# Layer norm, similarity and two feed-forward terms on 8 cores: the opening pass is interleaved by tiles of 512 tokens, and the W2 conversions move to one engine

**Profiler page.** How to read it: one execution, slowest core, us unless ns; L and a number is a source line. 1 busy time by engine, 2 the same in 40 slices (tenths; PEclk the granted TensorE clock), 3 DMA queues, 4 the chain that set the end, 5 groups by cost and what they waited for, 6 DMA issues and landing times.

```text
span 1063.2 us, 10237 instructions; the slowest of 8 cores (1052.1 to 1063.2 us)
## 1 busy us (share of the span) xinstructions
PE 775.8 (73%) x3528; PEld 321.3 (30%) x3528; DVE 236.2 (22%) x486; ACT 395.1 (37%) x544; POOL 94.8 (9%) x68
## 2 busy tenths in 40 slices
PE   0260079462479969959969969945599999899997
PEld 0130023121223432433433433312233433434333
DVE  4620133132320130130120223323311211201011
ACT  4654211413877146426127010003466075061430
POOL 0000000000000300210220210000001201302212
PEclk9995579876689989989989979978699998999999
DMA  8988722313520350230240220020330321302202
GB/s 240 284 268 251 254 72 79 108 52 93 184 99 1 119 178 20 100 120 18 100 137 2 100 80 0 1 80 1 119 99 21 119 99 37 123 0 76 83 20 80
DMA packets 33394, 104.10 MB, mean 98 GB/s; under 512 B 4672, under 2 KB 9920, under 8 KB 32832
## 3 DMA queue, kind: packets, MB, share of 16 engines
q1 hardware_dynamic: 28736, 86.67, 25.4%
q0 software_dynamic: 4608, 16.78, 3.9%
HBM read 86.63 MB, written 16.78 MB: 97 GB/s over the span
## 4 chain that ended last, share of the span: by engine, by line
PE 64%; DMA 17%; ACT 6%; DVE 6%; issue 5%; SPq 1%; DVEq 0%; ACTq 0%; POOL 0%; POOLq 0%
PE q L549 12%; PE s L413 12%; PE s L579 11%; PE s L585 11%; PE s L535 5%; PE s L539 5%; DMA xa<-x 4%; DMA xr<-x 3%; DMA crow<-crow 3%; PE s L592 3%; DMA wstage<-U 3%; PE s L516 2%; DMA wstage<-W 2%; DVE xnfm L509 1%; PE q L398 1%
## 5 line engine op out<-in xcount | busy, mean ns | idle before, releaser
L543 ACT ACTIVATE hbf<-s,fb1c 128x512 bf16<-128x512 f32 x256 | 175.3, 687 | 108.4 <-PE s L539 108.1
L549 PE MATMUL q<-hbf,u2sb 128*128 128x512 bf16 x512 | 154.1, 382 | 26.0 <-ACT hbf L543 17.9
L413 PE MATMUL s<-nfm 128*128 128x512 bf16 x640 | 158.4, 401 | 2.3 <-ACT nfm L382 1.2
L579 PE MATMUL s<-w2sb,xnfm 128*128 128x512 bf16 x512 | 126.5, 392 | 0.0
L572 POOL TENSOR_TENSOR wstage<-xr,b2b 128x1024 f32<-128x1024 f32 x32 | 75.4, 2356 | 538.9 <-DMA xr<-x 538.3
L585 PE MATMUL s<-w2sb,nfm 128*128 128x512 bf16 x512 | 123.4, 385 | 0.0
L535 PE MATMUL s<-pfm,v1sb 128*128 128x512 bf16 x256 | 99.5, 389 | 0.6 <-DVE outsb L597 0.6
L539 PE MATMUL s<-pfm,v1sb 128*128 128x512 bf16 x256 | 99.6, 389 | 0.0
L597 DVE TENSOR_TENSOR outsb<-s,wstage 128x512 f32<-128x512 f32 x64 | 44.2, 691 | 218.0 <-PE s L592 129.4
L398 PE MATMUL q<-vjunk,onesel 128*4 128x512 bf16 x48 | 18.9, 395 | 95.9 <-DVE vjunk L421 95.9
L372 PE MATMUL tb<-identbf,ntok 128*128 128x128 bf16 x256 | 29.1, 284 | 81.2 <-ACT ntok L365 52.5
(11 more groups left out here) (83 smaller groups left out, 504.2 us busy)
## 6 DMA issues: line engine op xcount, KB each, us to landing
xr<-x SPq DMA_DIRECT2D x82, 512.0 KB, 4.1
xa<-x SPq DMA_DIRECT2D x34, 512.0 KB, 5.8
out<-outsb POOLq DMA_DIRECT2D x32, 512.0 KB, 3.0
wstage<-W SPq DMA_DIRECT2D x8, 1024.0 KB, 6.3
outsb<-x SPq DMA_DIRECT2D x12, 512.0 KB, 9.4
wstage<-U SPq DMA_DIRECT2D x5, 1024.0 KB, 6.6
wstage<-V SPq DMA_DIRECT2D x5, 1024.0 KB, 6.4
b2b<-b SPq DMA_DIRECT2D x1, 512.0 KB, 6.3
```

What stands on the lines that cost most here:

```text
L413: e.matmul(bank[:, :], nfm[:, dc * 2048 + q * 128: dc * 2048 + (q + 1) * 128], nfm[:, dc * 2048 + kc * 512: dc * 2048 + (kc + 1) * 512], s ...
L543: e.activation(out=hbf[fc % 2][:, :], in_=hb[:, :], func=AFT.Gelu_apprx_tanh, scale=1.0, bias=fb1c[:, fc:fc + 1]),
L549: e.matmul([q0, q1][rc][:, :], u2sb[:, fc * 256 + rc * 128: fc * 256 + (rc + 1) * 128], hbf[fc % 2][:, :], start=(fc == 0), stop=(fc == 31)),
L579: e.matmul(bank[:, :], xf[:, dc * 512 + s_ * 128: dc * 512 + (s_ + 1) * 128], w2sb[:, dc * 1024 + h * 512: dc * 1024 + h * 512 + 512], sta ...
```

**Timings so far.**

| | before |
|---|---|
| time, median of 3 runs | 1076.23 us (1062.19 to 1163.28) |
| the profiled execution | 1064.7 us |
| its span | 1063.2 us |
| spans of the 8 cores | 1052.1 to 1063.2 us |
| TensorE matmul busy | 775.8 us (73%) |
| ScalarE busy | 395.1 us (37%) |
| VectorE busy | 236.2 us (22%) |
| DMA on the chain that ended last | 17% |
| HBM read, written | 86.63 MB, 16.78 MB |

**Task.**

```python
def reference(data, W1, b1, W2, U1, V1, fb1, U2, V2, b2):   # data: 16 x 2048 x 1024 f32
    xn = layernorm(data)                                    # over the last axis, eps 1e-5
    sq = sum(xn * xn, axis=-1)
    normed = xn * rsqrt(max(sq, 1e-12))
    sim = einsum('bnd,bmd->bnm', normed, normed)
    counter = sum(relu(sim), axis=-1)
    counter = softplus(counter @ W1 + b1)
    attn = concatenate([xn, counter], axis=-1) @ W2         # W2: 2048 x 1024
    ffn = (gelu(xn @ U1 @ V1 + fb1) @ U2) @ V2 + b2         # rank 256, d_ff 4096
    return data + attn + ffn
```

**Change tried.** The opening pass of the first sequence is split by tiles: for each tile of four blocks it now adds the statistics, the column arithmetic on that tile's 4 columns and the scaling and transposing, before it goes to the next tile. And the conversions of all eight W2 chunks are VectorE's; before, the odd ones were ScalarE's.

```diff
@@ emit_weights
             wname = names[id(dest)]
-            if eng_of[wname] == "V" and i % 2 == 0:
+            if eng_of[wname] == "V":
                 A("V", lambda e, stg=stg, dest=dest, off=off, n=n:
                   e.tensor_copy(dest[:, off:off + n], stg[:, :]),
                   reads=[("wstage", i % 2)], writes=[("w", wname)])
@@
-    emit_stats(0, range(NT), nslot=6, sum_on_v=True)
-    emit_colmath(0, 0, 16)
-    for t in range(NT):
-        emit_phase1_tile(0, t, nslot=6, cast_eng="S")
+    for g in range(NT):
+        emit_stats(0, [g], nslot=6, sum_on_v=True)
+        emit_colmath(0, 4 * g, 4 * g + 4)
+        emit_phase1_tile(0, g, nslot=6, cast_eng="S")
     emit_weights()
```

**Estimate beforehand.** Before 140 us, x and weight loads and engine order were taken to bound the kernel. Interleaving (+12.2 us) and the second part (some 2) give about 14: 1064.7 + 14 = 1079, plus a little for the median, 1082 us, range 1070 to 1098.

**Effect.** New time over old: 1.0151, so slower.

The changed kernel took 1081.57 us (median of 10 runs, the lowest 1078.04), against 1066.68 us for the kernel before (10 runs beside them). The ratio is 1.0151, with a 95% interval of 1.0131 to 1.0171: slower by 1.5%, or 16.1 us, and within 2%.

A forecast was written before the change was run, and what follows sets the result against it.

The forecast's parts named there:

- The round: Opening pass, per tile: last copies 2.1 us, four sums 5.3, column arithmetic 5.35, four scalings 5.2; 18 us in all.
- The end of the last scaling: Opening pass: first tile scaled at about 29.4 us, the fourth, three rounds later, at 83.4, against 67.8 before.
- The first weight conversion: After the opening pass: first chunk is loaded meanwhile, so its conversion begins at 83.4 us instead of 71.15, +12.2 us.
- the second part: W2 conversions: VectorE waits for the last chunk, 4.1 us later; conversion 0.67 us shorter over three rounds; some 2 us remain.
- early nfm buys nothing: Similarity stage: matmuls need all of nfm, and results leave by VectorE after its W2 conversions, ending at 137.2 us; no gain.
- the shift goes through whole: Behind the similarity results: VectorE free about 14 us later, everything chained to that shifts whole, 1064.7 + 14 = 1079 us.
- a median of the kernel before that lies above its profiled run: Whole kernel: a little is added to 1079 us because the median of before exceeds its profiled run, giving 1082 us.
- The way to over 2%, exposed second loads: Opening pass: buffers free only after scalings, so three exposed loads of 5 us give 1100 us; over 2% slower, chance 0.12.

**Why the prediction was right.**

The forecast was 1082 us, slower by 1.3% and within 2%; measured were 1081.57 us and a ratio of 1.0151 (1.0131 to 1.0171).

**The main cause: splitting the opening pass by tiles made a serial round of 17.35 us per tile, on a path on which everything behind depends.** Its product, `nfm`, is the scaled and transposed x that the similarity matmuls read. The interleaving alone, with the conversions as before, cost 12.5 us (ratio 1.0117). Within a round VectorE sums four blocks (5.4 us), does the column arithmetic (5.1), copies nfm in the gaps while ScalarE scales (4.9), copies the rest of nfm (2.0) and only then may sum the next tile. On all eight cores the last two rounds took 17.34 to 17.37 us, while ScalarE waited at most 1.1 us for loads of x between 20 and 80 us, so the engines set the round and not the loads. The arithmetic, done once on 16 columns before, is now done four times on 4 columns, and hardly any shorter: 5.35 us before, 5.1 in the rounds. Doing it twice in every round moved the last nfm copy by 20.3 us, 5.1 for each of the four, so it lies wholly on the path. Leaving it out of three rounds brought that copy forward by only 7.6 of some 15 us, because waits for the loads of x took its place. So two bounds of the round lie close together, the engines' serial work and the loads that wait for buffers, and with the arithmetic in it the first is the higher one.

**The round was forecast at 18 us** from the lines of the kernel before, and took 17.35. The small error is in the four scalings (5.2 forecast, 4.9 measured) and the arithmetic (5.35 and 5.1). The end of the last scaling was forecast at 83.4 us and came at 80.3: some 2 us less from three shorter rounds, and 1.2 because the first loads landed sooner on that core.

**The first weight conversion was forecast 12.2 us later**, with its load already there. By the cores' medians it came 13.3 us later, from the slowest core before to the slowest after 10.5. Three errors offset each other: the pass ended sooner than forecast, but the load was not quite there (ScalarE waited 1.36 us for it), and the reference of 71.15 us was that of the slowest core, where the median of the eight is 68.6.

**The term that was mis-sized is the second part, all W2 conversions on VectorE**, forecast at some 2 us: 4.1 for waiting for the last chunk, less 2 for a conversion 0.67 us shorter in three rounds of that buffer. Alone it cost 3.9 us (ratio 1.0037, 1.0021 to 1.0052), and the gain taken off was nearly absent: with it alone the last chunk's conversion started at 136.5 us, and before at 136.8. From the first conversion's start to the last one's it took 68.0 us, and 68.2 before. Why buffers freed sooner did not bring the loads forward is not shown.

**That early nfm buys nothing was right for the reason given.** VectorE empties the similarity results, and stands at its W2 conversions until the last chunk that it converts is there. With those conversions on ScalarE instead, in the kernel before, the first similarity result was taken at 71.8 us instead of 134.1 (medians), and the time fell to 1023.17 us (ratio 0.9596). Of these 62 us 43 reached the end. Most of the other 19 were lost in the same stage, where VectorE waits for loads of x that stand behind the weight loads: TensorE's long pause there grew from 20.8 to 41.2 us (medians). That early readiness of a single tile is worth nothing was not tried by itself; it follows from the program, in which every similarity matmul waits for all four tiles.

**That the shift goes through whole was right, nearly**: VectorE free 17.0 us later, the end 16.1 us later, and the two parts, each run alone, add to 16.4.

**The closeness of 1082 to 1081.57 is partly luck.** The shift was forecast at 14 us and measured at 16.1. The forecast then added some 3 us for a median of the kernel before that lies above its profiled run of 1064.7 us; that median, over ten runs, was 2.0 us above it. The forecast of 1.3% is the better test of the sum, and 1.5% was measured.

**The way to over 2%, exposed second loads**, did not come about in the changed kernel, where ScalarE waited 0.7 us for loads of x between 20 and 82 us. Its price of 5 us for each of three loads had no row under it. It was close: with the arithmetic out of the rounds, ScalarE waited about 17 us for loads of x, and half of the expected 15 us was lost to that. An order with sums and arithmetic one tile ahead of the scalings, which I expected to help, gave a ratio of 1.0189 (1.0113 to 1.0265), no gain: its load queue stood still for 11.6 us at the first reload, behind a buffer that the next tile still used, and the DMA's share of the stretch from 20 to 60 us fell to 0.50, from 0.96 before and 0.82 with the change.

The arithmetic shrinks so little because each of its operations costs nearly the same on 4 columns as on 16: the two-input operations took 0.16 against 0.17 us and followed each other at 0.27 against 0.28 us. The Trainium skill, page "VectorE: DVE Perf Modes", section "The TRN2 errata", has every VectorE operation that reads SBUF pay a fixed cost per instruction, measured there at about 150 cycles at 0.96 GHz on a copy of 2048 elements. By it, an estimate, such an operation takes 173 ns on 16 columns and 160 ns on 4. The traces here agree, with the 0.17 and 0.16 us above.

The Trainium skill, page "DMA: Bandwidth & Descriptors", section "Rules for kernel authors", advises to issue a DMA early and wait for it late, so that its fixed setup cost overlaps with compute. No run here separates that setup cost. The traces go the way of the advice all the same: from 20 to 60 us the DMA's share was 0.96 where the pass read ahead over all 16 blocks, and 0.82 where each round issued its loads only as its buffers came free.

**What to carry to other kernels.**

Before a pass is split so that its first part is ready early, look at what the consumer waits for last: here it needed all parts, and an engine whose queue stood elsewhere, so early readiness was worth nothing and each split of a chain of small operations added nearly the whole chain again, 5.1 us where it had been 5.35. Where each engine executes in program order, add up one round across the engines, the waits of the short chain included, and compare it with the time that the round's loads take, with their waits for buffers; the larger one bounds the round from below. Here these were 17.35 us, and 13.9 to 16.2 us for the rounds that were left when the arithmetic was taken out. And an operation at the head of an engine's queue that waits for data holds back everything behind it: moving the four W2 conversions off the engine that empties PSUM was worth 43 us here, measured on the kernel before, more than twice what the change lost.

**What was not expected of the hardware.**

The rounds that the engines set have the same length on every core: 17.34 to 17.37 us for the last two rounds of the changed kernel, on all eight, and 22.5 to 22.7 with the arithmetic done twice. With the arithmetic left out of three rounds, where ScalarE waits for loads, the same rounds took 13.9 to 16.2 us. The start of the last nfm copy shows it less clearly. In the three runs bound by the engines it lay within 1.8 to 2.4 us over the cores (80.5 to 82.8 us in the changed kernel). Of those that wait for loads, the spread was 4.2 to 8.4 us in four (5.2 in the kernel before, 64.0 to 69.2; 8.4 with the order one tile ahead, 79.7 to 88.1), but 1.2 us (65.9 to 67.1) in a fifth, which has the opening pass of the kernel before and only the conversions moved to VectorE. Each is one profiled execution, so the spread of a pass that waits for loads is itself not steady.
